# Moving sixteen gathers per layer ahead of the others in a graph network kernel

## The diff under test

Four groups of four gathers come first in the list of groups. Each takes one slot of four neighbouring tiles, among tiles 14 to 21; the two slots are the first two of every node. When layer 0 has gathered tile 21, DVE sorts the kept ranks of these eight tiles so far that the two highest stand in slots 0 and 1; from the lowest of them a register value per group is worked out, the number of stored chunks that the group waits for. Chunks now go from high ranks down. DVE adds the rows of the four groups to the tiles' own rows (`base`) before tile 0. The dense stage's buffers are moved off the ring's first ten groups.

```diff
+    AT = range(T - 11, T - 3)
+    WIDE = range(T - 7, T - 3)
+    for a in (0, 1, 2, 3):
+        own_slots.append(4)
+        shared_slots.append(range(0))
+        GROUPS.append((AT[a % 2 * 4], -2, a // 2, 4))
     for t in range(T):
-        full, rest = divmod(PLAN_T[t], GW)
-        k0 = 0
+        k0 = 2 if t in AT else 0
+        full, rest = divmod(PLAN_T[t] - k0, GW)
...
-    CH = [(c, min(4, T - c)) for c in range(0, T, 4)]
+    CH = [(max(c - 4, 0), min(4, c)) for c in range(T, 0, -4)]
...
         carve = carver(G_flat, R * GW * W)
+        carve(10 * GW * W)
         cb = carve(3 * 2 * 4 * D).rearrange("p (k b f) -> p k b f", k=3, b=2)
...
                 for c, (t0, nt) in enumerate(CH):
                     sp.wait_ge(p_copied.sem, p_copied.at(l, c + 1))
+                    if 1 <= c <= NC - 2:
+                        sp.wait_ge(p_stored.sem, p_stored.at(l, 16 * c))
                     sp.dma_start(p_table[t0 * P:(t0 + nt) * P, :].rearrange("(t p) f -> p t f", p=P),
...
             def gather(l):
-                for n, (t, _, k0, _) in enumerate(GROUPS):
+                if l:
+                    pool.wait_ge(s_need, 1)
+                    needs = [pool.value_load(need_i[0:1, l - 1, a:a + 1], min_val=p_stored.at(l - 1, 16),
+                                             max_val=p_stored.at(l - 1, 16 * NC)) for a in range(len(AHEAD))]
+                for n, (t, ahead, k0, _) in enumerate(GROUPS):
                     table, w = (p_table, 2 * D) if l else (p0_table, W)
+                    if l and n in AHEAD:
+                        pool.wait_ge(p_stored.sem, needs[n])
+                        pool.sem_inc(s_turn, 1)
+                    elif l and n == len(AHEAD):
+                        pool.wait_ge(p_stored.sem, p_stored.at(l - 1, 16 * NC))
...
                     for j in range(own_slots[n]):
+                        named = index[:, t + j, k0:k0 + 1] if n in AHEAD else index[:, t, k0 + j:k0 + j + 1]
                         g.indirect_dma_start(G[:, n % R, j, 0:w], None, table,
-                                             bass.IndirectOffsetOnAxis(ap=index[:, t, k0 + j:k0 + j + 1], axis=0))\
+                                             bass.IndirectOffsetOnAxis(ap=named, axis=0))\
                             .then_inc(gathered[n % R].sem, 16)
...
             for l in range(L):
-                if l:
-                    pool.wait_ge(p_stored.sem, p_stored.at(l - 1, 16 * NC))
                 gather(l)
...
             def bases(l):
                 act.wait_ge(p_copied.sem, p_copied.at(l, 0))
-                for c, (t0, nt) in enumerate(CH):
+                for c, (t0, nt) in reversed(list(enumerate(CH))):
...
+            def take_ahead(l, n):
+                t = GROUPS[n][0]
+                if n == AHEAD[0]:
+                    dve.wait_ge(base_ready.sem, base_ready.at(l, NC))
+                    if l == 0:
+                        dve.wait_ge(s_firstp, 16 * NC)
+                if n in AHEAD[2:]:
+                    dve.wait_ge(dve_used.sem, dve_used.at(l, n - 1))
+                dve.wait_ge(gathered[n % R].sem, gathered[n % R].at(l, slot_before[n]))
+                sums = base[:, t:t + 4, S1:S2 + 1, :].rearrange("p t a d -> p t (a d)")
+                most, least = base[:, t:t + 4, TOP, :], base[:, t:t + 4, LOW, :]
+                here = G[:, n % R, :, 0:D]
+                TT(sums, sums, G[:, n % R, :, 0:2 * D], ALU.add)
+                TT(most, most, here, ALU.max)
+                TT(least, least, here, ALU.min).then_inc(dve_used.sem, 1)
+
+            def order_slots():
+                dve.wait_ge(rank_kept.sem, rank_kept.at(0, kept_to[tile_groups[AT[-1]][-1]]))
+                A, B = sort_a, sort_b
+                wide = slice(WIDE[0] - AT[0], WIDE[-1] + 1 - AT[0])
+                plain, extra = index[:, AT[0]:AT[-1] + 1, 0:16], index[:, WIDE[0]:WIDE[-1] + 1, 16:18]
...
+                def apart(x, y, above, below):
+                    ch.step(TT(above, x, y, ALU.max))
+                    ch.step(TT(below, x, y, ALU.min))
+                    ch.wait()
+
+                for i in range(2):
+                    apart(A[:, wide, i:i + 2], A[:, wide, 16:18], B[:, wide, 0:2], A[:, wide, 16:18])
+                    ch.step(v.tensor_copy(A[:, wide, i:i + 2], B[:, wide, 0:2]))
+                    ch.wait()
+                    if i == 0:
+                        apart(A[:, :, 0:8], A[:, :, 8:16], B[:, :, 0:8], A[:, :, 8:16])
+                        apart(B[:, :, 0:4], B[:, :, 4:8], A[:, :, 0:4], A[:, :, 4:8])
+                        apart(A[:, :, 0:2], A[:, :, 2:4], B[:, :, 0:2], A[:, :, 2:4])
+                        apart(B[:, :, 0:1], B[:, :, 1:2], A[:, :, 0:1], A[:, :, 1:2])
...
+                for i in range(2):
+                    ch.step(v.tensor_reduce(least_of[:, 2 * i:2 * i + 2],
+                                            A[:, :, i].rearrange("p (h t) -> p h t", h=2), AX.X, ALU.min))
+                ch.step(v.tensor_copy(plain, A[:, :, 0:16]))
+                ch.step(v.tensor_copy(extra, A[:, wide, 16:18]))
...
                         if END[n - 3] == 2:
                             borrow(l)
+                        if l == 0 and END[n - 3] == AT[-1]:
+                            order_slots()
+                        if l == 0 and END[n - 3] == AT[-1] + 1:
+                            least_ranks()
+                        if l == 0 and END[n - 3] == AT[-1] + 2:
+                            chunks_needed()
```

More of the change, by code:

```diff
@@ L141, in build @@
     PLAN_T = PLAN[:T - 1] + [OWN_K]
+    AT = range(T - 11, T - 3)
+    WIDE = range(T - 7, T - 3)
+    assert all(PLAN_T[t] - 1 >= (18 if t in WIDE else 16) for t in AT)
+    for a in (0, 1, 2, 3):
+        own_slots.append(4)
+        shared_slots.append(range(0))
+        GROUPS.append((AT[a % 2 * 4], -2, a // 2, 4))
     for t in range(T):
-        full, rest = divmod(PLAN_T[t], GW)
-        k0 = 0
+        k0 = 2 if t in AT else 0
+        full, rest = divmod(PLAN_T[t] - k0, GW)
         sizes = [GW] + [rest] * (rest > 0) + [GW] * (full - 1)
@@ L173, in build @@
     tile_groups = [[n for n, g in enumerate(GROUPS) if g[0] == t and g[1] >= 0] for t in range(T)]
-    early_groups = [n for n, g in enumerate(GROUPS) if g[1] < 0]
+    early_groups = [n for n, g in enumerate(GROUPS) if g[1] == -1]
+    AHEAD = [n for n, g in enumerate(GROUPS) if g[1] == -2]
     END = {tile_groups[t][-1]: t for t in range(T)}
     CLOSE = {tile_groups[t][-1]: t for t in range(T - 1)}
-    CH = [(c, min(4, T - c)) for c in range(0, T, 4)]
+    CH = [(max(c - 4, 0), min(4, c)) for c in range(T, 0, -4)]
     NC = len(CH)
-    chunk_of = [c for c, (_, nt) in enumerate(CH) for _ in range(nt)]
+    chunk_of = {t: c for c, (t0, nt) in enumerate(CH) for t in range(t0, t0 + nt)}
+    tiles_done = [sum(nt for _, nt in CH[:c]) for c in range(NC)]
     INV_N = 1.0 / N
@@ L314, in build @@
         ex_rank = sb("ex_rank", [P, 1], I32)
+        sort_a = sb("sort_a", [P, len(AT), 18])
+        sort_b = sb("sort_b", [P, len(AT), 8])
+        least_of = sb("least_of", [P, 4])
+        least_t = sb("least_t", [4, 1])
+        need_f = sb("need_f", [1, 3, 4])
+        need_i = sb("need_i", [1, 2, 4], I32)
         tot = sb("tot", [P, 2, 2 * D])
@@ L403, in build @@
         rank_kept = Signal(sem("ranks_kept"), NG)
+        s_sorted = sem("first_slots_sorted")
+        s_leastT = sem("least_ranks_turned")
+        s_least = sem("least_ranks_known")
+        s_leastR = sem("least_ranks_in_a_row")
+        s_need = sem("chunks_needed")
         begun = Signal(sem("tiles_begun"), T - 1)
@@ L519, in _ @@
                     .then_inc(s_sidx, 16)
[L520 to L523, removed]
+            for c, (t0, nt) in enumerate(CH):
+                sp.wait_ge(p_copied.sem, p_copied.at(-1, c + 1))
+                sp.dma_start(p_table[t0 * P:(t0 + nt) * P, :].rearrange("(t p) f -> p t f", p=P),
+                             base[:, t0:t0 + nt, TOP:SQR + 1, :].rearrange("p t a d -> p t (a d)")).then_inc(s_firstp, 16)
             def shared_rows(l):
@@ L528, in shared_rows @@
                 if l == 0:
-                    sp.wait_ge(s_firstp, 16 * len(SHARED))
+                    sp.wait_ge(s_firstp, 16 * NC)
                 else:
@@ L693, in _ @@
             for l in range(L):
-                if l:
-                    pool.wait_ge(p_stored.sem, p_stored.at(l - 1, 16 * NC))
                 gather(l)
[L697 to L701, removed]
+            for c, (t0, nt) in enumerate(CH):
+                for i in range(nt):
+                    pool.wait_ge(f_done, tiles_done[c] + i + 1)
+                    g.indirect_dma_start(out, bass.IndirectOffsetOnAxis(ap=index[:, t0 + i, NODE:NODE + 1], axis=0),
+                                         o_sb[:, c % 2, i * D:(i + 1) * D], None,
+                                         bounds_check=N - 1, oob_is_err=False).then_inc(f_out[c % 2], 16)
             for c in (NC - 2, NC - 1):
@@ L856, in update @@
```

(73 more changed lines are left out.)

## What the kernel has to compute

```python
for l in range(3):
    msg = concat([h[src], h[dst]], -1) @ Mw[l].T + Mb[l]
    deg = segment_sum(1, dst);  s1 = segment_sum(msg, dst);  s2 = segment_sum(msg * msg, dst)
    mx, mn = segment_max(msg, dst), segment_min(msg, dst)
    mean = s1 / deg;  var = relu(s2 / deg - mean * mean);  std = sqrt(var + 1e-30)
    agg = concat([mx, mn, std, var], -1);  logd = log(deg + 1)
    u = concat([h, agg, agg * (logd / 4), agg * (4 / logd)], -1) @ Uw[l].T + Ub[l]
    u = batchnorm(u / sqrt(N))                       # statistics over all nodes
    h = leaky_relu(u @ mix_w[l].T + mix_b[l], 0.01) + h
    h = elu(layernorm(h))
return layernorm(x + h)
```

## Where the time went without the edit

| | |
|---|---|
| median of 3 runs | 2191.56 us |
| profiled execution | 2193.42 us, span 2191.7 us |
| PE / DVE / ACT / GpSimd busy | 701.7 / 1096.5 / 461.9 / 1219.3 us |
| gathers from `p_by_rank` | 774, 732.1 us busy |
| gathers from `p_by_node` | 387, 366.2 us busy |
| mean DMA rate | 86 GB/s |
| mean granted TensorE clock | 0.653 of full speed |

### One profiled run, no edit

One profiled execution on the slowest core, in us unless ns is written; L12 is line 12 of the kernel. 1 busy time (PEld: TensorE's weight loads), 2 busy tenths in 40 slices (PEclk: granted clock), 3 DMA queues, 4 the chain that ended last, 5 costly groups with the idle time before them and its releaser, 6 DMA issues. The chain is left out here.

```text
span 2191.7 us, 10333 instructions
## 1 busy us (share of the span) xinstructions
PE 701.7 (32%) x2106; PEld 398.7 (18%) x2106; DVE 1096.5 (50%) x2142; ACT 461.9 (21%) x1025; POOL 1219.3 (56%) x1356
## 2 busy tenths in 40 slices
PE   5522333223222272142322222272232322223155
PEld 5321121111111131021111111131111111111022
DVE  8802454455454843155545543753135545346564
ACT  0115121112111163021111111145011111112025
POOL 2757556567666107655666656405746666667604
PEclk9995666666665685566666565576556655556568
DMA  6254333333333123333333223214323323333300
GB/s 61 59 151 128 82 101 99 80 91 105 90 93 88 29 88 110 96 88 95 90 91 93 86 86 96 60 39 122 104 74 100 92 84 91 88 92 103 86 0 30
DMA packets 98721, 188.61 MB, mean 86 GB/s; under 512 B 34326, under 2 KB 58598, under 8 KB 98654
## 3 DMA queue, kind: packets, MB, share of 16 engines
q0 software_dynamic: 59968, 160.68, 26.2%
q1 hardware_dynamic: 38691, 27.30, 5.3%
HBM read 169.15 MB, written 16.29 MB: 85 GB/s over the span
## 5 line engine op out<-in xcount | busy, mean ns | idle before, releaser
L687 POOL DMA_INDIRECT G<-p_by_rank,index x774 | 732.1, 946 | 597.0 <-issue 232.4
L687 POOL DMA_INDIRECT G<-p_by_node,index x387 | 366.2, 946 | 217.0 <-issue 111.9
L1335 DVE TENSOR_TENSOR ps<-ps,G 128x1024 f32<-128x1024 f32 (+3 forms) x237 | 264.8, 1117 | 426.4 <-ACT ps L1007 221.8
L864 PE MATMUL ps<-w_u_sb,aggT 128*128 128x384 f32 x576 | 287.9, 661 | 82.0 <-ACT aggT L1033 65.3
L849 PE MATMUL ps<-wide_ident,agg 128*128 128x128 f32 x288 | 80.3, 434 | 726.4 <-issue 447.3
L1501 DVE SCALAR_TENSOR_TENSOR u_sb<-ps,amp,u_sb 128x128 f32<-128x128 f32 x75 | 26.3, 351 | 492.7 <-ACT u_sb L1039 371.0
L864 PEld LDWEIGHTS ps<-w_u_sb,aggT 128*128 128x128 f32 x576 | 157.4, 276 | 236.0 <-issue 122.4
L871 PE MATMUL ps<-wide_ident,u_sb 128*128 128x128 f32 x75 | 30.2, 403 | 517.8 <-DVE u_sb L1503 358.8
L849 PEld LDWEIGHTS ps<-wide_ident,agg 128*128 128x128 f32 x288 | 51.5, 217 | 745.1 <-issue 458.8
L1039 ACT ACTIVATE u_sb<-ps 128x128 f32<-128x128 f32 x75 | 20.8, 277 | 626.5 <-remote 451.9
L1337 DVE TENSOR_TENSOR ps<-ps,G 128x512 f32<-128x512 f32 (+3 forms) x237 | 150.3, 634 | 0.0
(11 more groups left out here) (240 smaller groups left out, 1311.1 us busy)
## 6 DMA issues: line engine op xcount, KB each, us to landing
G<-p_by_rank,index POOLq DMA_INDIRECT x774
G<-p_by_node,index POOLq DMA_INDIRECT x387
p_by_rank<-base SPq DMA_DIRECT2D x12, 512.0 KB, 2.9
p_by_node<-G SPq DMA_DIRECT2D x6, 514.0 KB
w_u_sb<-in_w_u SPq DMA_DIRECT2D x3, 768.0 KB
x_r<-rows_by_rank SPq DMA_DIRECT2D x1, 1600.0 KB
p_by_rank<-base SPq DMA_DIRECT2D x12, 128.0 KB, 2.6
windows<-src_pad SPq DMA_DIRECT2D x1, 1118.0 KB, 24.9
```

The costliest lines, as they stand in the source:

```text
L687: g.indirect_dma_start(G[:, n % R, j, 0:w], None, table, bass.IndirectOffsetOnAxis(ap=index[:, t, k0 + j:k0 + j + 1], axis=0))\
L864: ins = mm(z, aggT[:, t % 2, i * D:(i + 1) * D], w_u_sb[:, i, :], start=False, stop=i == 3)
L1335: TT(run[:, 0:nk, :], run[:, 0:nk, :], G[:, n % R, 0:nk, 0:2 * D], ALU.add)
```

## Forecast, written ahead of the run

It took the gather stage to be bound by GpSimd issuing gathers at about 1.25 us each; 2191.6 - 40 (early gathers) + 6 (delays) + 5 (sort) + 3 (contention) = 2165.6 us, predicted as 2166 us, range 2142 to 2190 us.

## On the chip

The kernel now needs 0.63% more time.

The changed kernel takes 2207.27 us (median of 26 runs, 2194.28 to 2217.45), the kernel before 2193.72 us (26 runs, 2182.51 to 2203.13). The ratio is 1.0063, 95% interval 1.0047 to 1.0078: slower by some 13.6 us, where 2166 us were forecast. The profiled execution took 2196.32 us, 11 us under the median, so a part of the loss isn't in its trace.

The account below looks back on a forecast made before the run.

Parts of the forecast that it names:

- 40 us of gathers gained: Idle table waits ahead of the last two layers: 16 gathers of 1.25 us moved into each, 40 us in all.
- 14 us of costs: Set against the gain: 6 us for ACT and DVE delays, 5 us for layer 0's sort, 3 us for contention.
- slower 0.12: Whole kernel: chance 0.12 of being slower by over 0.3%.
- "5 us" for layer 0: Sort on DVE in layer 0, shortly before its crowded tail: 10 us of work, half hidden, so 5 us.
- 6 us off: Early in the layer: ACT and DVE delays fill the ring and don't shrink with fewer gathers, about 6 us lost.
- 20 us a boundary: Table wait ahead of each of the last two layers: 16 early gathers of 1.25 us take 20 us of GpSimd work.
- two of seven chunks: Dense stage: highest-rank sources need two or three of seven stored chunks, so nearly all sixteen gathers fit before the last store.
- contention at 3 us: Dense stage: early gathers running beside it cost another 3 us.
- DVE's adding is only moved: DVE's adding of gathered rows: same slots in slightly narrower pieces, moved and not added to; no cost given.
- The way to the other side: Dense stage: gathers bring two holds of about 20 us; with the sort exposed at 10 us, 2202 us.

## Afterwards

### Why the prediction was wrong

It said 2166 us, 40 us of gathers gained less 14 us of costs, and gave slower 0.12. The time was 2207 us, outside the range of 2142 to 2190 us.

**The main cause is the start of layer 0, which the prediction priced at nothing.** There sixteen more gathers stand ahead of the place at which GpSimd used to stop for 6.4 us. Without the stop ACT and DVE stand idle for 27 to 32 us at a time during the first projection, whose last square ends at 230 us instead of 174 us. With a stop put back after the sixteen gathers, and nothing else changed, the kernel took 2169.3 us against 2192.4 us of the changed kernel on the same chip: 23 us (19 us with the changed kernel's longest of six executions left out), with the ratio to the kernel before at 1.003 instead of 1.016. And with the stop alone taken from the kernel before, that kernel took 24 us more (2190.1 against 2166.2 us). Layer 0 took 605 to 614 us in the changed kernel, 586 and 587 us before, 591 and 592 us with the stop put back. Part of this may come back later: with the stop put back, the gather stages of layers 1 and 2 took 570 us each in both traces, from the 17th gather to the last, against 557 to 572 us in the changed kernel and 559 to 567 us before.

**The step that failed: "5 us" for layer 0.** The prediction looked there for the sort alone, put at 10 us and half hidden. DVE's 30 recorded operations of the sort took 4.8 us from the first to the end of the last, and the twelve for the minimum and the four register values 1.9 us more; the size was overrated, the place was wrong. It had seen idle stretches of ACT and DVE of 24.7 to 35.3 us "while gathers go at full rate", took 6 us off for them, and didn't ask what ended them or what the change would bring under such a stream. The reading was too coarse, too: ACT's 32.3 and DVE's 35.3 us are one stretch, as DVE waited for ACT, and GpSimd itself stood still for its last 9.6 us (from 924.9 us on, in the kernel before):

```profile
940.37 0.94 POOL L687 DMA_INDIRECT G<-p_by_rank,index  x1 [15.44 <-DVE ps L1337]
```

**The gain: 20 us a boundary was forecast, about 12 us measured.** The early gathers started once two of seven chunks were stored, as forecast, but the dense stage beside them took 27 to 28 us for its seven chunks instead of 20.5 us (23 to 25 us on the two chips on which the kernel before takes 2163 and 2166 us). The forecast put contention at 3 us in all. With all sixteen gathers held back until the table was whole, the stage took 20.5 us again. On one chip that cost 22 us over both boundaries: the worth of the early start, where 40 less 3 us were expected.

**The rest of the change isn't free.** "DVE's adding is only moved" left out what stands around it. With the stop put back in layer 0 and all ahead groups (the sixteen gathers) late, the kernel took 1.0137 of the kernel before (25 us between the medians). Layer 0 has some 8 us of them, and the first wait for the table nearly 5 us. Which part is the sort, the adding ahead of tile 0, the new order of chunks, the waits between stores or the moved buffers wasn't separated. In terms of ratios: this rest +1.4%, lost stop +1.3%, early start -0.95%; the sum, +1.7%, is near the +1.6% of the chip on which the last two were measured. On the chip of the +1.4% it doesn't come out: there the changed kernel took 0.75% less than the one with the stop put back and all ahead groups late, where the last two terms together would make it 0.3% more. If the early start is worth 22 us there too, the lost stop cost only some 9 us on it (22 less 12.7 us; an estimate), though layer 0 was 19 us shorter with the stop put back. So the three sizes don't carry from chip to chip.

**The way to the other side** was named as such stretches inside the dense stage, two of 20 us. There the dense stage grew by 2 to 8 us a boundary, too little to undo the gain; the large stretches struck elsewhere, in the projection. That the time came out slower is thus not for the reason given.

What stays open: why the changed kernel costs 0.6% on two occasions and 1.6% on another chip; what the lost stop costs where the loss is 0.6%, since the stop alone wasn't put back there; and whether the rest of the gather stage is truly longer after an early start (557 to 572 us, against 556 to 567 us in the kernel before, with its stop or without; the ranges overlap).

### What to carry to other kernels

An engine's wait can be what lets others work, as here GpSimd's 6.4 us stop in the projection. Before taking away or moving a wait of GpSimd, look at what ACT and DVE do in the microseconds after it, and at the first phase of the kernel, not only at the steady one. Work moved into an idle stretch of one engine is worth the stretch less what the others lose in it: here 20 us of gathers stretched a 20 us stage by up to 8 us. An execution that was profiled can lie 11 or even 27 us from its kernel's median, so compare medians of one chip, and stages over several traces.

### What the runs showed of the hardware

While GpSimd issued gathers of 128 rows every 1.25 us without a break, ACT and DVE stood idle for up to 32 us at a time in the projection, ahead of what they do on PE's results. How such a stretch ends, the traces show only in part. Where GpSimd stopped for a moment in the projection, ACT went on 3.0 us (stop put back) and 3.6 us (kernel before) later. But stretches ended inside the stream as well: in the changed kernel DVE went on at 178.5 and 211.4 us and ACT at 189.0 us, while gathers were issued until 215.6 us. ACT's next copy of a transposed chunk, at 221.2 us, came 5.6 us after the stop but also 32.2 us after the one before it, just as that one had come 32.2 us after the copy at 156.8 us. And in layer 1 of the kernel before ACT went on only 9.6 us after GpSimd had stopped. What is shown is that taking the 6.4 us stop away brings the long stretches and putting one back removes them from the projection; in that kernel ACT stood idle for 23.8 and 34.5 us later, from 219.7 and 250.4 us on. Two windows of the changed kernel, in the stream and after its end (columns: busy PE, PEld, DVE, ACT, POOL, then granted clock, DMA share, GB/s):

```profile
160.00:190.00 30.00, 0.71 (x3) 0.35 (x2) 0.69 (x1) 1.00 (x2) 22.70 (x25) 0.50 0.45 123
...
225.00:230.00 5.00, 2.47 (x10) 2.21 (x10) 2.18 (x4) 2.79 (x7) 0.00 (x0) 0.50 0.43 153
```

In 30 us PE, DVE and ACT worked 0.7, 0.7 and 1.0 us, and in 5 us without GpSimd 2.5, 2.2 and 2.8 us. TensorE's granted clock was at its lower level, 1.2 GHz, in both, so the clock isn't the reason. Nor is DMA full: its share is 0.45 in one and 0.43 in the other. Through which path the stream holds the others up, no run here shows.

Nor does a lock between engines account for it. The Trainium skill, SBUF — State Buffer, section SBUF: two separate sides, says that only the port pair shared by DVE and GpSimd makes engines wait for each other on their way to SBUF, and that PE and ACT never wait for it; here ACT was idle for 31.1 us twice, nearly all of it during the stream, so either something else holds it, or what it waits for is late. On the latter the Trainium skill, Perfetto Trace Analysis, section Tensor Engine Instruction (MATMUL, LD_WEIGHTS), says that a matmul's end is an estimate and that its semaphore update is pushed only once PSUM has acknowledged the writes. A late signal of PE would thus not be seen in its rows. The rows agree as far as they go: the start of ACT at 221.21 us, after 31.09 us of idle time, reads transposes that PE's own row ends at 192.58 us, 28.6 us earlier.
